# Relu moved to ScalarE, softmax denominators summed into all partitions, and another order of PSUM regions, in an attention plus ternary feed-forward kernel

## What was changed

It has three parts. In attention the ones matmul has 128 columns of ones instead of one, so the denominator lands in all partitions; the reciprocal runs on 128 partitions, and the matmul that spread it and the copy out of PSUM are gone. The last six score groups of a head use only the first two PSUM regions. In fc, relu runs on ScalarE with two half buffers for its result, and each of the four PSUM banks of a strip is released by a semaphore of its own.

```diff
-        ones_cb = E0(nc.sbuf_tensor("ones_cb", [128, 1], BF16))
+        ones_cb = E0(nc.sbuf_tensor("ones_cb", [128, 128], BF16))
...
                 def emit_group(c, gi):
-                    fg = GFG[0]
-                    GFG[0] += 1
-                    reg = REG[fg % 3]
+                    lg = c * 8 + gi
+                    if lg < 58:
+                        reg = REG[P3[0] % 3]
+                        P3[0] += 1
+                        if reg == LASTREG[0]:
+                            reg = REG[P3[0] % 3]
+                            P3[0] += 1
+                    else:
+                        reg = REG[0] if LASTREG[0] != REG[0] else REG[1]
+                    LASTREG[0] = reg
-                    war = exp_flat[fg - 3] if fg >= 3 else None
+                    war = REGION_LAST_EXP.get(reg)
...
                 def emit_ones(c, half):
-                    war = (evac_done[c-1] if c >= 1 else
-                           (prev["evac_last"] if prev else None)) if half == 0 else None
+                    war = (recip_done[c-1] if c >= 1 else
+                           (prev["recip_last"] if prev else None)) if half == 0 else None
-                            ins = t.matmul(psum[0:1, DF0:DF0+W], ones_cb[:],
+                            ins = t.matmul(psum[:, DF0:DF0+W], ones_cb[:],
...
                 def emit_recip(c):
-                        v.reciprocal(df_sb[0:1, 0:W], psum[0:1, DF0:DF0+W]).then_inc(sem_v, 1)
+                        v.reciprocal(rb_sb[:], psum[:, DF0:DF0+W]).then_inc(sem_v, 1)
...
                 def emit_bcast(c):
-                        t.wait_ge(sem_v, recip_done[c])
-                        t.matmul(psum[:, RB0:RB0+W], ones_rf[0:1, :], df_sb[0:1, 0:W],
-                                 start=True, stop=True).then_inc(sem_t, 1)
...
-                        v.tensor_copy(rb_sb[:], psum[:, RB0:RB0+W]).then_inc(sem_v, 1)
...
-            relu_t = E3(nc.sbuf_tensor("relu_t", [128, 512], F32))
-            zer_b = E3(nc.sbuf_tensor("zer_b", [128, 512], BF16))
+            relu_t = E3(nc.sbuf_tensor("relu_t", [128, 1024], F32))
...
                     for tc in range(4):
                         for cb in range(NCB):
                             ins = t.matmul(psum[:, reg + tc*512: reg + (tc+1)*512],
...
-                    ins.then_inc(sem_t, 1)
+                        ins.then_inc(sem_t, 1)
...
-                        v.scalar_tensor_tensor(relu_t[:],
-                                               psum[:, reg+hh*512:reg+(hh+1)*512],
-                                               tcols[:, 2:3], zer_b[:], ALU.mult,
-                                               ALU.max).then_inc(sem_v, 1)
-                    em("vector", f)
-                    fc_relu.append(sv.inc())
+                        s.activation(relu_t[:, (hh % 2)*512:(hh % 2)*512+512],
+                                     psum[:, reg+hh*512:reg+(hh+1)*512],
+                                     AF.Relu, scale=tcols[:, 2:3]).then_inc(sem_s, 1)
+                    em("scalar", f)
+                    fc_relu.append(ss.inc())
```

More of the change, by code:

```diff
@@ L412, in build_nc @@
             rb_sb = E2(nc.sbuf_tensor("rb_sb", [128, W], F32))
-            df_sb = rb_sb
             o_sb = [E2(nc.sbuf_tensor("o_sb0", [128, W], BF16))] * 2
@@ L462, in build_nc @@
             HEAD_MIL = []
-            GFG = [0]
-            exp_flat = []
+            P3 = [0]
+            LASTREG = [None]
+            REGION_LAST_EXP = {}
             last_c_exp = [None]
@@ L637, in plan_head @@
                 av_done = [[None, None] for _ in range(NCH)]
-                bc_done = [None] * NCH
                 evac_done = [None] * NCH
@@ L685, in emit_group @@
                     exp_done[c][gi] = ev
-                    exp_flat.append(ev)
+                    REGION_LAST_EXP[reg] = ev
                     if reg == REG[2]:
@@ L747, in emit_recip @@
                 def emit_recip(c):
-                    war = bc_done[c-1] if c >= 1 else (prev["bc_last"] if prev else None)
+                    war = evac_done[c-1] if c >= 1 else (prev["evac_last"] if prev else None)
                     def f(v, c=c, war=war):
@@ L751, in f @@
                         if war is not None:
-                            v.wait_ge(sem_t, war)
-                        v.reciprocal(df_sb[0:1, 0:W], psum[0:1, DF0:DF0+W]).then_inc(sem_v, 1)
+                            v.wait_ge(sem_v, war)
+                        v.reciprocal(rb_sb[:], psum[:, DF0:DF0+W]).then_inc(sem_v, 1)
                     em("vector", f)
@@ L757, in emit_bcast, with f @@
                 def emit_bcast(c):
-                    def f(t, c=c):
-                        t.wait_ge(sem_v, recip_done[c])
-                        t.matmul(psum[:, RB0:RB0+W], ones_rf[0:1, :], df_sb[0:1, 0:W],
-                                 start=True, stop=True).then_inc(sem_t, 1)
[L762 to L765, removed]
-                        v.wait_ge(sem_t, av_done[c][1])
-                        v.tensor_copy(rb_sb[:], psum[:, RB0:RB0+W]).then_inc(sem_v, 1)
-                    em("vector", f)
[L769 to L772, removed]
+                    war = o_stores[c-1] if c >= 1 else (prev["o_last"] if prev else None)
+                    def f(v, c=c, war=war):
+                        v.wait_ge(sem_v, recip_done[c])
+                        v.wait_ge(sem_t, av_done[c][1])
                         if war is not None:
@@ L820, in plan_head @@
                 mil["evac_last"] = evac_done[NCH-1]
-                mil["bc_last"] = bc_done[NCH-1]
+                mil["recip_last"] = recip_done[NCH-1]
                 mil["o_last"] = o_stores[NCH-1]
@@ L969, in build_nc @@
                 trn = fc_tern[fb]
-                war = 4*(fb-2)+3 if fb >= 2 else None
+                war = fc_relu[4*(fb-2)+3] if fb >= 2 else None
                 def f(t, fb=fb, reg=reg, trn=trn, war=war):
@@ L973, in f @@
                     if war is not None:
-                        t.wait_ge(sem_v, fc_relu[war])
+                        t.wait_ge(sem_s, war)
                     for tc in range(4):
@@ L980, in f @@
                                            start=(cb == 0), stop=(cb == NCB-1))
-                    ins.then_inc(sem_t, 1)
+                        ins.then_inc(sem_t, 1)
                 em("tensor", f)
-                fc_mm.append(st.inc())
+                mmv = [st.inc() for _ in range(4)]
+                fc_mm.append(mmv[3])
                 for hh in range(4):
[L985 to L991, removed]
-                        v.scalar_tensor_tensor(relu_t[:],
-                                               psum[:, reg+hh*512:reg+(hh+1)*512],
-                                               tcols[:, 2:3], zer_b[:], ALU.mult,
-                                               ALU.max).then_inc(sem_v, 1)
-                    em("vector", f)
-                    fc_relu.append(sv.inc())
+                    gi = 4*fb + hh
+                    rwar = fc_sq[gi-2] if gi >= 2 else None
+                    mmw = mmv[hh]
+                    def f(s, reg=reg, hh=hh, rwar=rwar, mmw=mmw):
+                        s.wait_ge(sem_t, mmw)
+                        if rwar is not None:
+                            s.wait_ge(sem_s, rwar)
+                        s.activation(relu_t[:, (hh % 2)*512:(hh % 2)*512+512],
[3 more added lines that the diff above has]
+                    fc_relu.append(ss.inc())
                     rv = fc_relu[-1]
@@ L1000, in f @@
                     def f(s, fb=fb, hh=hh, rv=rv, war2=war2):
-                        s.wait_ge(sem_v, rv)
+                        s.wait_ge(sem_s, rv)
                         if war2 is not None:
                             s.wait_ge(*war2)
-                        s.activation(hT_t[fb % 2][:, hh*512:(hh+1)*512], relu_t[:],
+                        s.activation(hT_t[fb % 2][:, hh*512:(hh+1)*512],
+                                     relu_t[:, (hh % 2)*512:(hh % 2)*512+512],
                                      AF.Square).then_inc(sem_s, 1)
```

## The program it belongs to

```python
xn = layernorm(x)                                   # x: (4, 4096, 2048)
q, k = rope(xn @ Wq + bq), rope(xn @ Wk + bk)       # 16 heads of 128
attn = softmax(q @ k.T / sqrt(128)) * tril          # masked after the softmax
o = (attn @ (xn @ Wv + bv)) @ Wo + bo
# ternarize(w) = +m, 0 or -m by w > 0.7 m, w < -0.7 m; m = mean(|w|)
h = square(relu(xn @ ternarize(w_fc).T))            # w_fc: (5120, 2048)
out = x + o + h @ ternarize(w_proj).T               # w_proj: (2048, 5120)
```

## The kernel as it stood

| what | value |
|---|---|
| time, median of 4 runs (lowest to highest) | 6317.57 us (6041.7 to 6440.38) |
| profiled execution: time, span of its slowest core | 6043.73 us, 6042.2 us |
| busy: PE, DVE, ACT, POOL | 67%, 23%, 24%, 12% |
| exp on ACT (L681), 128x1024 | 1024 times, 1027 ns |
| fc matmul (L977), 128x512 | 2560 times, 421 ns |
| second feed-forward matmul (L1077), 128x512 | 2560 times, 383 ns |
| relu on DVE (L992), square on ACT (L1004), 128x512 | 160 times each, 751 ns, 629 ns |
| store of qprs (L929), issue to landing | 2.2 us |
| loads of wpr_b and wfc_b, issue to landing | 4.8 us, 6.9 us |

### Profiler output for the unedited kernel

How to read it: one execution, slowest core, us unless ns; L and a number is a source line. 1 busy time by engine, 2 the same in 40 slices (tenths; PEclk the granted TensorE clock), 3 DMA queues, 4 the chain that set the end, 5 groups by cost and what they waited for, 6 DMA issues and landing times.

```text
span 6042.2 us, 67286 instructions; the slowest of 8 cores (6008.1 to 6042.2 us)
## 1 busy us (share of the span) xinstructions
PE 4056.1 (67%) x24148; PEld 2284.3 (38%) x24148; DVE 1405.5 (23%) x2147; ACT 1462.8 (24%) x1857; POOL 702.9 (12%) x1218
## 2 busy tenths in 40 slices
PE   0068786666776767767677666755555554999978
PEld 0067664334443344433444334422222221444433
DVE  3211112222222222211122111233333332000001
ACT  6300003333433334444444444400000000000000
POOL 0022220000000000000000000022222222000000
PEclk9999988888998889988899889977777777999989
DMA  6731221222122221222211222122222223766574
GB/s 208 200 90 46 49 52 52 62 62 56 20 54 62 62 56 24 49 62 62 56 35 39 62 62 56 54 105 105 105 104 105 104 105 105 236 230 230 188 176 148
DMA packets 364637, 564.46 MB, mean 93 GB/s; under 512 B 226336, under 2 KB 259104, under 8 KB 341024
## 3 DMA queue, kind: packets, MB, share of 16 engines
q1 hardware_dynamic: 228128, 383.90, 21.2%
q0 software_dynamic: 136192, 176.25, 11.8%
HBM read 434.21 MB, written 117.44 MB: 91 GB/s over the span
## 4 chain that ended last, share of the span: by engine, by line
PE 52%; DMA 17%; DVE 12%; ACT 8%; issue 7%; SPq 1%; POOL 1%; DVEq 0%; ACTq 0%; another core or an unknown queue 0%; POOLq 0%
PE psum L977 11%; PE psum L1077 8%; PE psum L700 8%; PE psum L352 7%; PE psum L658 5%; PE psum L582 5%; ACT expT L681 4%; DMA stb<-wprT 4%; DMA stb<-wfcT 4%; PE psum L1168 4%; PE psum L737 4%; DMA x_t<-xp 2%; DMA qsw_b<-qe_b 2%; DMA hT_tc<-hT_scr 2%; DVE relu_t L992 2%
## 5 line engine op out<-in xcount | busy, mean ns | idle before, releaser
L681 ACT ACTIVATE expT<-psum 128x1024 bf16<-128x1024 f32 x1024 | 971.2, 1027 | 701.4 <-PE psum L737 642.0
L977 PE MATMUL psum<-xnT,qfc 128*128 128x512 bf16 x2560 | 649.9, 421 | 545.4 <-DVE qfc L964 545.4
L658 PE MATMUL psum<-qrotT,krotT 128*128 128x256 bf16 x4096 | 594.8, 282 | 248.0 <-ACT expT L681 161.5
L977 PEld LDWEIGHTS psum<-xnT,qfc 128*128 128x128 bf16 x2560 | 268.9, 106 | 926.0 <-issue 686.0
L1077 PE MATMUL psum<-qpr,hT_tc 128*128 128x512 bf16 x2560 | 561.7, 383 | 65.1 <-DMA hT_tc<-hT_scr 65.1
L352 PE MATMUL psum<-wv_sl,xnT 128*128 128x256 bf16 x4096 | 466.2, 278 | 174.4 <-DMA xnT<-xn_scr 90.3
L582 PE MATMUL psum<-xnT,wqk_k 128*128 128x512 bf16 x2048 | 465.7, 389 | 161.4 <-ACT qe_b L535 152.6
L658 PEld LDWEIGHTS psum<-qrotT,krotT 128*128 128x128 bf16 x4096 | 358.0, 100 | 462.4 <-issue 416.6
L700 PE MATMUL psum<-expT,ones_cb 128*1 128x256 bf16 x4096 | 497.8, 275 | 0.4 <-DVE o_sb L775 0.4
L352 PEld LDWEIGHTS psum<-wv_sl,xnT 128*128 128x128 bf16 x4096 | 407.5, 100 | 233.8 <-issue 179.1
L522 PE MATMUL psum<-xnT,wqk_q 128*128 128x512 bf16 x1024 | 273.9, 436 | 301.2 <-DMA wqk_q<-wq 171.0
(11 more groups left out here) (86 smaller groups left out, 2602.9 us busy)
## 6 DMA issues: line engine op xcount, KB each, us to landing
hT_tc<-hT_scr SPq DMA_DIRECT2D x32, 2560.0 KB, 13.5
stb<-wfcT SPq DMA_DIRECT2D x160, 256.0 KB, 2.9
stb<-wprT SPq DMA_DIRECT2D x160, 256.0 KB, 3.1
wpr_b<-wprT SPq DMA_DIRECT2D x40, 1024.0 KB, 4.8
wfc_b<-wfc SPq DMA_DIRECT2D x40, 1024.0 KB, 6.9
x_t<-xp SPq DMA_DIRECT2D x32, 1024.0 KB, 7.9
qsw_b<-qe_b POOLq DMA_DIRECT2D x192, 128.0 KB, 2.2
qpr_scr<-qprs POOLq DMA_DIRECT2D x160, 128.0 KB, 2.2
```

Of the source, the lines that this page charges most:

```text
L658: ins = t.matmul(psum[:, reg+pos*256: reg+pos*256+256], krotT[:, kb*128:(kb+1)*128], qrotT[:, c*W:(c+1)*W], start=(pos % 2 == 0), stop=(po ...
L681: s.activation(expT[:, g0*W:(g0+4)*W], psum[:, reg:reg+1024], AF.Exp, scale=SCALE).then_inc(sem_s, 1)
L977: ins = t.matmul(psum[:, reg + tc*512: reg + (tc+1)*512], qfc[fb % 2][:, cb*128:(cb+1)*128], xnT[:, cb*T + tc*512: cb*T + (tc+1)*512], sta ...
```

## Expected

Bound: a serial loop in the first feed-forward stage, TensorE waiting while VectorE empties PSUM and builds the next ternary weights. 6044 - 571 + 11 = 5484 us; with 5730 from the run spread, forecast 5630 us, range 5420 to 5790.

## On the chip

Change in run time: -9.5%.

The changed kernel is faster: 5482.08 us, median of 7 runs (5469.17 to 5936.78). Its time is 0.9053 of the time of the kernel before, 95% interval 0.9037 to 0.9068. In some executions of either kernel the cores of one die run at a lower clock and longer; the ratio leaves these out, so it is not the quotient of the medians (6196.66 us before, 10 runs). The profiled execution took 5477.91 us against 6043.73, its slowest core 5476.4 against 6042.2.

The account below looks back on a forecast made before the run.

Parts of the forecast that it names:

- the feed-forward stage: First feed-forward stage: 40 strips at an estimated 15.6 us each, 624 us, a saving of 571 us.
- attention: Attention: broadcast removal some -1.1 us x 16, two PSUM regions +1.8 us x 16; net +11 us.
- The main cause: First feed-forward stage: with relu on ScalarE, VectorE builds strip n+1 while TensorE runs strip n; TensorE had waited 545.4 us.
- The loop that remains: Feed-forward, through single store buffer qprs: some 17.5 us from end of strip n to start of n+2; 31.2 us for two strips.
- The strip: First feed-forward stage: a strip of 64 matmuls without pauses would take 13.7 us, at 0.213 us each.
- The landing: Store loop through qprs in the feed-forward stage: landing of the qpr store, 2.2 us.
- The broadcast in attention: Attention: broadcast matmul (0.69 us) and copy lie mostly beside the loop, counting only at a head's end; some -1.1 us x 16.
- The two regions: Attention, each head: two regions instead of three make two score groups wait one exp more, +1.8 us x 16.
- The wider ones matmul: Attention: the ones matmul with more columns costs nothing per row.
- The release of single banks: Feed-forward store loop: only the last relu and square counted after a strip, about 1.3 us.
- The rival: Feed-forward stores and loads land over 10 us later each; strip near 28 us, profiled time near 5980 us; within 2% 0.04, slower 0.01.
- The headline number: Whole kernel: 5630 us, set between 5484 for a profiled-like execution and 5730 with the spread of earlier runs.

## Looking back

### Why the prediction was right, and which terms were off

The forecast was faster, 5630 us with a range of 5420 to 5790; measured were 5482 us and a ratio of 0.905. For an execution like the profiled one its sum gave 5484 us, and that execution took 5478. That the sum came so close is luck: two terms missed in opposite directions, the feed-forward stage by 41 us (624 forecast, 665 measured) and attention by 49 us (11 us slower forecast, 38 us faster in the traces).

**The main cause.** In the first feed-forward stage VectorE worked its stream in order: it waited for strip n to be multiplied (a strip is 64 matmuls), took relu of it (5.5 us with its waits for the squares), and only then built the ternary weights of strip n+1 (7.3 us), while TensorE stood still for about 13.6 us. With relu out of that place, VectorE builds strip n+1 while TensorE runs strip n. TensorE's idle time in the stage fell from 545.4 to 86.9 us and its busy time from 649.9 to 577.8 us, the stage from 1195 to 665. With the feed-forward part of the change alone the kernel took 0.9105 of the time before, which is 541 us of the whole gain. This step of the prediction was right. That it is the place in the stream and not the engine was shown by a kernel with relu on VectorE again, but issued behind the next strip's ternary passes: the kernel took 0.8906 of the time before, with 116.4 us of relu on VectorE and 14.3 us of idle TensorE. (In that kernel the hT stores moved behind the next qpr store as well, but a second qprs buffer, which opens the same wait, is worth only 91 us of the stage.)

**The loop that remains: mechanism right, size too small.** The prediction named the loop through the single buffer qprs, in which ternary weights of w_proj wait to be stored: last square, hT issues, qpr issues, landing, three ternary passes, 17.5 us from the end of one strip to the start of the next but one, hence 15.6 us a strip and 624 us for the stage. With a second qprs buffer the stage fell from 665 to 574 us and the kernel from 0.905 to 0.890 of the time before, so the loop is the right one. But a strip took 16.6 us on average, the stage 665. On the slowest core early strips did keep the forecast (15.3 us). Later the strips paired up: two without a pause, then one pause of about 5 us, 34.3 us a pair, where two early strips take 30.7. Two terms of the sum were too small there. The strip was taken at 13.7 us, but one behind a pause of 5 us took about 15.3 (a pair of 29.30 less 13.97), as its first matmuls ran at the lower clock of 1.2 GHz. This holds for nearly every pair. (Even without a pause it is 13.97: the 0.213 us a matmul came from 50 weight loads in 10.67 us, in which only 49 steps lie.) The other term is the stores, and it differs from pair to pair. The landing was taken as 2.2 us, the median of the page; in the pair that was looked at, one of its two landings took 4.3 us (from the end of the last qpr issue at 4279.93 us to the ternary pass at 4284.22 us), the other 1.9. Of the 39 landings that VectorE waited for, counted like this, four took 3.9 to 4.3 us, the first 2.6 and the others 1.7 to 2.2. In the next pair, of 35.4 us, both took 1.7, and there the eight hT issues took 6.1 us (4309.58 to 4315.64) in place of 4.88. What makes a landing or an issue slow was not looked into.

The Trainium skill, page "DMA: Bandwidth & Descriptors", section "Anatomy of one DMA — SWDGE (gpsimd) path", fits such a store as 2.0 us plus its bytes over 436e3; an estimate by that page for these 128 KB is 2.3 us. The median of the trace agrees (2.2 us); the landing ahead of the long pause (4.3 us) does not, and the measurement decides.

**The broadcast in attention: wrong.** The prediction held that the broadcast matmul and the copy "lie mostly beside the loop of exp, scores, ones and AV", and with the two PSUM regions came to +11 us. With the attention part alone the kernel took 0.9942, 35 us less. The step that failed took the broadcast as free in the middle of a head, and did not ask what stood behind it in TensorE's stream: in the chunk that was looked at, for a reciprocal of 1.7 us, TensorE stood 1.12 us, the next scores came late, and ScalarE, which goes through four exps in a row, ran dry for 0.45 us in the middle. Without it four exps took 3.77 us on end and that chunk 11.79 us in place of 12.62. The gain shrinks where the product with V is longer than the reciprocal: 13.47 us in place of 13.71 four chunks later. Over the 16 heads, from the second product with V of the first chunk to that of the sixth, the mean is 66.2 us before and 63.7 after: 2.6 us a head or 41 us, more than the whole gain, as the two regions take some back. No run took the broadcast out by itself; that it is the cause is read from these traces.

**The two regions: about right inside a head, less in the kernel.** Forecast were 1.8 us a head, 29 us. A head's last two chunks took 26.1 us on average with two regions and 24.6 with three to the end, so 1.5 us a head; 0.6 us of it came back before the next head's first chunk was through. For the kernel it was 0.9029 with three regions against 0.9053, intervals of about 0.0017 on either side: a cost of some 14 us is likely there, and not shown.

**The wider ones matmul: right.** 4096 of them took 493.5 us with 128 columns of ones, 497.8 with one. Their weight loads grew from 326.4 to 402.3 us, but run beside the matmuls: the idle time ahead of these matmuls was 0.4 us before and none after.

**The release of single banks.** The prediction counted only the last relu and square, 1.3 us, and did not say what that is worth. With one signal a strip the kernel took 0.921 in place of 0.905 and the stage 750 us in place of 665. The four relu and square pairs then come after the strip, 5.4 us in the pair of strips that was looked at, and lengthen the same store loop.

**The rival.** Loads and stores that land over 10 us later at the higher rate did not come up: from issue to landing the loads of wpr_b and wfc_b took 4.8 and 7.0 us after the change (4.8 and 6.9 before), the qpr store 2.2 as before. With a second qprs buffer the stage moved 218 GB/s, against 102 before the change, and TensorE waited 17.3 us in all. The price put on this rival, near 28 us a strip, does not follow from the prediction's own loop either: a landing 10 us later makes 31.2 us for two strips 41.2, or 20.6 a strip, and 25.6 if a load in the same path came 10 us later too.

**The headline number.** The 5630 us were pulled up from 5484 by the spread of the runs before; of the seven runs after four lay between 5469 and 5482 us, so their median has nothing of that spread, and 5630 is 148 us too high.

### What to carry to other kernels

An engine runs its stream in order, so ask what an instruction that waits keeps behind it, not only what it costs itself: a relu of 3 us a strip kept 7.3 us of ternary passes behind it, and TensorE stood for 13.6 us; a broadcast of 0.67 us made another engine run dry. After such a decoupling look for the next single buffer in the loop, and for what stands ahead of its store in the queue that issues it; here one more buffer gave another 91 us. When a sum comes out right, check its terms.

### What the runs showed of the hardware

A pause of 1.4 us between strips cost nothing of the clock, one of about 5 us did. In between it went both ways: one strip behind 2.8 us ran at a granted clock of 1.00 and took 13.97 us, another behind 2.85 us took 15.51. On this core the shortest pause with a loss was 2.65 us (0.72 in the next 6 us), the longest without one 3.70 us (1.00); with the feed-forward part alone a pause of 2.25 us had one too (29.65 us for the two strips behind it, in place of 27.94). Stretches of the kernel after: the strip behind 2.8 us, the starts behind 3.70 and 2.65 us, the starts of two strips behind a long pause, and the rest of the last (us from start to end and length, busy us and count of PE, PEld, DVE, ACT, POOL, then PEclk, DMA share, GB/s).

```profile
3918.00:3933.00 15.00, 13.97 (x64) 6.19 (x64) 7.47 (x5) 4.07 (x7) 7.36 (x12) 1.00 0.59 211
...
4059.00:4065.00 6.00, 5.71 (x27) 2.65 (x28) 1.32 (x2) 1.32 (x2) 5.86 (x10) 1.00 0.46 156
...
4121.00:4127.00 6.00, 5.88 (x20) 2.41 (x21) 1.29 (x1) 0.43 (x1) 6.00 (x11) 0.72 0.56 203
...
4222.00:4228.00 6.00, 6.00 (x22) 2.38 (x22) 1.33 (x2) 0.78 (x2) 3.94 (x7) 0.77 0.53 187
4256.00:4261.00 5.00, 4.85 (x17) 1.96 (x18) 1.37 (x1) 0.00 (x0) 4.21 (x7) 0.71 0.55 195
4262.00:4285.00 23.00, 23.00 (x108) 10.35 (x106) 8.05 (x5) 8.43 (x13) 6.37 (x12) 1.00 0.39 138
```

Behind the long pause the clock is at 0.71 to 0.77 on average for the first 5 or 6 us, a mixture of 1.2 and 2.4 GHz, and then at 1.00. The weight loads show it too:

```profile
4257.38 0.15 PEld L966 LDWEIGHTS psum<-xnT,qfc 128*128 128x128 bf16 x1 [0.28 <-issue]
4257.81 0.15 PEld L966 LDWEIGHTS psum<-xnT,qfc 128*128 128x128 bf16 x1 [0.28 <-issue]
...
4259.00 2.90 PEld L966 LDWEIGHTS psum<-xnT,qfc 128*128 128x128 bf16 x14 [0.19 <-issue]
```

They come 0.43 us apart at first and 0.21 us apart later (2.90 us for 14). The Trainium skill, page "TensorE: Matmul & The Clock Gate", section on the HAM clock gate (Part 1), says that the array drops to half clock after idleness and that matmuls of 512 columns then start 426.7 ns apart in place of 215.7; the trace agrees, with 0.43 us and 13.97/64 = 0.218 us. So a long pause costs more than its length, here by 15.3 - 13.97 or 1.3 us a pair of strips.

Two loops that meet only at the engine they share (here those of the even and of the odd strips) can sit evenly spaced or in pairs. In the changed kernel the stage ran mostly in the first way up to the eleventh strip, later mostly in the second. With the feed-forward part of the change alone it was the other way round: mostly pairs first, and seven evenly spaced strips, 15.4 us apart, from 4397.68 to 4490.34 us; other cores of the changed kernel's profiled execution mix the two ways in another order. What tips it was not looked into.
